# Two transposes moved to DMA, one copy moved to POOL and one multiply-add moved to DVE in a quantised FFN kernel

### Which function is being tuned?

```python
def cond(v, q, W3, b3, W2, b2):
    q_emb = relu(q @ W3 + b3)
    v_sum = sum(v, axis=1, keepdims=True)
    x = (N * v + v_sum) * q_emb[:, None, :]        # N = 32 tokens
    return relu(x @ W2 + b2)

def quant(x):
    s = 127 / clip(max(abs(x), axis=-1), 1e-5)
    return clip(round(x * s), -128, 127) / s

def ffn(x, w13, w2, norm_w):                       # hidden size 704
    x1, x3 = split(quant(x) @ w13.T)
    gated = relu(x1) ** 2 * x3
    inner = gated * rsqrt(mean(gated ** 2) + 1e-5) * norm_w
    return quant(inner) @ w2.T

out = x + ffn(cond(x, cond_1024, W3, b3, W2, b2), w13, w2, norm_w)
```

### What does the change do?

Three things are done together. The rounded hidden rows of tiles 6 and later are turned by a DMA transpose instead of PE, and ACT copies them from SBUF instead of PSUM. In steps 6 to 29, the copy of the turned gated rows of tile s-2 into `iqT` is taken from ACT and is put at the end of POOL's step s, behind `inv2` of tile s. DVE follows its token sum with a multiply-add in place on the x tile (N times x plus the sum), and POOL makes `zT` with a single product instead of two passes and a small product. The queue that issues the transposes also waits for `iqT` of two tiles back before it turns gated rows.

```diff
--- before.py
+++ after.py
@@ -113,13 +113,11 @@
         w2_hi = sb("w2_hi", [P, CHUNKS, D], F32R)
         w2_lo = sb("w2_lo", [P, WHOLE, D], F32R)
         qemb = sb("qemb", [P, KD, B])
-        qemb_n = sb("qemb_n", [P, KD, B])
 
 
         x_res = sb("x_res", [P, 4, D])
         xT = sb("xT", [P, X_SLOTS, KD, PER, N])
         total = sb("total", [P, 2, KD, PER])
-        total_q = sb("total_q", [P, 2, KD, PER])
         zT = sb("zT", [P, UNROLL, KD, PER, N])
         hb = sb("hb", [P, 2, D])
 
@@ -134,6 +132,8 @@
         gq = sb("gq", [P, 2, 2 * TURNS * P], I8)
 
         turned = sb("turned", [P, 2, TURNS, P], I16)
+
+        turned_hidden = sb("turned_hidden", [P, 2, P], I16)
         iqT = sb("iqT", [P, 2, CHUNKS, P], F32R)
         y = sb("y", [P, 4, D])
 
@@ -180,7 +180,6 @@
         shifted_ready = sem("shifted_ready")
         qemb_ps_ready = sem("qemb_ps_ready")
         qemb_ready = sem("qemb_ready")
-        qemb_n_ready = sem("qemb_n_ready")
         w13_rounded = [[sem(f"w13_rounded{part}_{bank}") for bank in range(2)] for part in range(PARTS)]
         w13_split = [[sem(f"w13_split{part}_{bank}") for bank in range(2)] for part in range(PARTS)]
         w2_rounded = sem("w2_rounded")
@@ -190,8 +189,6 @@
         x_res_last_loaded = [sem(f"x_res_last_loaded{j}") for j in range(2)]
         y_stored = [sem(f"y_stored{j}") for j in range(2)]
         total_ready = sem("total_ready")
-        total_q_ready = sem("total_q_ready")
-        xq_ready = sem("xq_ready")
         zT_ready = sem("zT_ready")
         h_ready = sem("h_ready")
         hb_ready = sem("hb_ready")
@@ -216,6 +213,8 @@
         gq_ready = sem("gq_ready")
         turn_g_ready = sem("turn_g_ready")
         turned_ready = [sem(f"turned_ready{j}") for j in range(2)]
+        turned_hidden_ready = [sem(f"turned_hidden_ready{j}") for j in range(2)]
+        copy_asked = sem("copy_asked")
         turn_asked = sem("turn_asked")
         iqT_ready = sem("iqT_ready")
         out_ready = sem("out_ready")
@@ -238,6 +237,7 @@
         LAST = TILES - 1 + DOWN_BEHIND
         LOOP_FROM, LOOP_TO = 6, TILES - 2 - SUM_AHEAD
         DMA_FROM, DMA_TO = 2, TILES - 2
+        HIDDEN_DMA_FROM = LOOP_FROM
 
         class Tile:
 
@@ -310,6 +310,15 @@
                 engine.wait_ge(turned_ready[t.j], (t.i * (UNROLL // 2) + (t.c // 2 + 1) - DMA_FROM // 2) * 16)
             else:
                 engine.wait_ge(turn_g_ready, turns_before(t))
+
+        def hidden_by_dma(t):
+            return not isinstance(t.i, int) or t.index >= HIDDEN_DMA_FROM
+
+        def wait_turned_hidden(engine, t):
+            if hidden_by_dma(t):
+                engine.wait_ge(turned_hidden_ready[t.j], (t.i * (UNROLL // 2) + (t.c // 2 + 1) - HIDDEN_DMA_FROM // 2) * 16)
+            else:
+                done(engine, turn_h_ready, t)
 
         def slot(t):
             return t.j if t.ahead(2).live else t.j + 2
@@ -364,8 +373,17 @@
                 if t.live:
                     done(sp, y_ready, t)
                     sp.dma_start(out_t[bass.ds(t.index, 1), :, :], y[:, slot(t), :]).then_inc(y_stored[t.j], 16)
+                t = s.ahead(ROUND_AHEAD)
+                if t.live and hidden_by_dma(t):
+                    done(sp, hq_ready, t)
+                    sp.sem_inc(turn_asked, 1)
+                    sp.dma_start_transpose(turned_hidden[:, t.j, :], hq[:, t.j, :].bitcast(I16)).then_inc(turned_hidden_ready[t.j], 16)
                 t = s.ahead(-1)
                 if t.live and by_dma(t):
+                    if not t.before(DMA_FROM + 2):
+
+                        done(sp, iqT_ready, t.ahead(-2))
+                        sp.sem_inc(turn_asked, 1)
                     done(sp, gq_ready, t)
                     sp.sem_inc(turn_asked, 1)
                     sp.dma_start_transpose(turned[:, t.j, :, :], gq[:, t.j, :].bitcast(I16)).then_inc(turned_ready[t.j], 16)
@@ -395,39 +413,24 @@
                                pattern=[[-1, P]], channel_multiplier=1).then_inc(ident_ready, 1)
 
 
+            def leave_turn_by_pool(t):
+
+                wait_turned(pool, t)
+                done(pool, out_ready, t.ahead(-2))
+                pool.sem_inc(copy_asked, 1)
+                pool.tensor_copy(out=iqT[:, t.j, :, :].rearrange("p (k b) n -> p k b n", b=2),
+                                 in_=turned[:, t.j, :, :].rearrange("p k n -> p (k n)").bitcast(I8).rearrange("p (k n b) -> p k b n", k=TURNS, b=2)).then_inc(iqT_ready, 1)
+
             def scale_x(t):
 
                 batches = bass.ds(t.index * PER, PER)
                 if t.first_is(1):
-                    pool.wait_ge(qemb_n_ready, 1)
-                if not t.before(SCALE_AHEAD + DOWN_BEHIND):
-
-
-                    done(pool, gq_mostly_ready, t.ahead(-SCALE_AHEAD - 1))
-                x_loaded(pool, t)
+                    pool.wait_ge(qemb_ready, 1)
+                done(pool, shifted_ready, t)
                 done(pool, h_ready, t.ahead(-UNROLL))
-                pool.tensor_tensor(zT[:, t.q, :, :, :], xT[:, t.q, :, :, :], qemb_n[:, :, batches].unsqueeze(3).to_broadcast([P, KD, PER, N]),
-                                   ALU.mult).then_inc(xq_ready, 1)
-                done(pool, total_ready, t)
-                pool.tensor_tensor(total_q[:, t.j, :, :], total[:, t.j, :, :], qemb[:, :, batches], ALU.mult).then_inc(total_q_ready, 1)
-                done(pool, xq_ready, t.ahead(-1))
-                done(pool, total_q_ready, t.ahead(-1))
-                if t.first_is(1):
-                    done(pool, zT_ready, t.ahead(-1))
-                pool.tensor_tensor(zT[:, t.q, :, :, :], zT[:, t.q, :, :, :], total_q[:, t.j, :, :].unsqueeze(3).to_broadcast([P, KD, PER, N]),
-                                   ALU.add).then_inc(zT_ready, 1)
-
-            def leave_turn_by_pool(t):
-
-                wait_turned(pool, t)
-                done(pool, out_ready, t.ahead(-2))
-                done(pool, iqT_ready, t.ahead(-1))
-                pool.tensor_copy(out=iqT[:, t.j, :, :].rearrange("p (k b) n -> p k b n", b=2),
-                                 in_=turned[:, t.j, :, :].rearrange("p k n -> p (k n)").bitcast(I8).rearrange("p (k n b) -> p k b n", k=TURNS, b=2)).then_inc(iqT_ready, 1)
-
-            pool.wait_ge(qemb_ready, 1)
-            done(pool, zT_ready, Tile(0, 0))
-            pool.tensor_scalar(qemb_n[:], qemb[:], float(N), None, ALU.mult).then_inc(qemb_n_ready, 1)
+                pool.tensor_tensor(zT[:, t.q, :, :, :], xT[:, t.q, :, :, :], qemb[:, :, batches].unsqueeze(3).to_broadcast([P, KD, PER, N]),
+                                   ALU.mult).then_inc(zT_ready, 1)
+
             scale_x(Tile(0, 1))
             scale_x(Tile(0, 2))
             scale_x(Tile(0, 3))
@@ -464,6 +467,11 @@
                     pool.tensor_tensor(inv2[:, t.q:t.q + 1], steps[:, t.j, 0:1], powers[:, t.j, 1:2], ALU.mult).then_inc(inv2_ready, 1)
                 if s.before(DOWN_BEHIND):
                     scale_x(s.ahead(SCALE_AHEAD))
+                if not s.before(LOOP_FROM) and s.ahead(2).live:
+                    leave_turn_by_pool(s.ahead(-TURN_BEHIND))
+                if s.first_is(LOOP_FROM - 1):
+
+                    done(pool, iqT_ready, s.ahead(-TURN_BEHIND))
 
             run(pool, step)
 
@@ -583,7 +591,8 @@
                 if cond.live:
                     condition(cond)
                 if s.ahead(TURN_AHEAD).live and not filling:
-                    turn_hidden(s.ahead(TURN_AHEAD))
+                    if not hidden_by_dma(s.ahead(TURN_AHEAD)):
+                        turn_hidden(s.ahead(TURN_AHEAD))
                 turned_tile = s.ahead(-TURN_BEHIND)
                 turn_late = turned_tile.live and s.first_is(TILES)
                 if turned_tile.live and not s.first_is(TILES + 1) and not by_dma(turned_tile) and not turn_late:
@@ -626,12 +635,16 @@
             def hidden_normed(t):
 
                 scale_known(act, t)
-                done(act, turn_h_ready, t.ahead(-2))
+                if not t.before(2):
+                    wait_turned_hidden(act, t.ahead(-2))
                 act.activation(hq[:, t.j, :], hb[:, t.j, :], ACT.Relu, scale=scale_of(t)).then_inc(hq_ready, 1)
 
             def leave_turn_hidden(t):
-                done(act, turn_h_ready, t)
-                act.activation(xqT[:, t.j, :, :], turn_h.bitcast(I8).rearrange("p (n k) -> p k n", k=KD), ACT.Copy).then_inc(xqT_ready, 1)
+                wait_turned_hidden(act, t)
+
+                done(act, x3_ready, t.ahead(-2))
+                pairs = turned_hidden[:, t.j, :] if hidden_by_dma(t) else turn_h
+                act.activation(xqT[:, t.j, :, :], pairs.bitcast(I8).rearrange("p (n k) -> p k n", k=KD), ACT.Copy).then_inc(xqT_ready, 1)
 
             def leave_turn(t):
                 wait_turned(act, t)
@@ -690,7 +703,6 @@
 
                 full = not s.before(LOOP_FROM) and s.live and not s.first_is(TILES - 2)
                 if full:
-                    leave_turn(s.ahead(-TURN_BEHIND))
```

(24 more changed lines are left out.)

### What does the profiler show before the change?

One profiled execution on the slowest core, in us unless ns is written; L12 is line 12 of the kernel. 1 busy time (PEld: TensorE's weight loads), 2 busy tenths in 40 slices (PEclk: granted clock), 3 DMA queues, 4 the chain that ended last, 5 costly groups with the idle time before them and its releaser, 6 DMA issues.

```text
span 176.1 us, 4154 instructions
## 1 busy us (share of the span) xinstructions
PE 167.3 (95%) x1055; PEld 154.0 (87%) x1055; DVE 146.8 (83%) x343; ACT 138.0 (78%) x267; POOL 117.4 (67%) x235
## 2 busy tenths in 40 slices
PE   7999987999989999999999999999999999999573
PEld 2578876999989999999999999999999999999573
DVE  1787998989699999998889889888888987788952
ACT  2288978898689888888988888888889888897630
POOL 1579975988747887778767758586767683336630
PEclk9999999999999999999999999999999999999979
DMA  5992210223434434333334333433333332233521
GB/s 148 325 378 80 60 32 4 66 72 115 112 89 112 113 84 126 88 95 105 97 101 112 99 103 112 112 100 99 93 99 89 104 82 67 75 86 86 151 80 60
DMA packets 26637, 18.52 MB, mean 105 GB/s; under 512 B 13313, under 2 KB 25474, under 8 KB 26626
## 3 DMA queue, kind: packets, MB, share of 16 engines
q1 hardware_dynamic: 26626, 18.40, 36.4%
HBM read 11.44 MB, written 4.19 MB: 89 GB/s over the span
## 4 chain that ended last, share of the span: by engine, by line
PE 65%; ACT 3%; DVE 3%; DMA 2%; issue 2%; DVEq 0%; ACTq 0%; SPq 0%
PE ps_x L514 33%; PE ps_out L563 19%; PE ps_h L496 10%; DMA turned<-gq 2%; PE ps_x L563 2%; ACT iqT L641 1%; DVE y L831 1%; PE ps_turn_h L504 1%; DVE gq L819 1%; DVE gq L812 1%; ACT r L681 0%; DVE g L756 0%; ACT rr L684 0%; ACT gg L701 0%; ACT hq L630 0%
## 5 line engine op out<-in xcount | busy, mean ns | idle before, releaser
L514 PE MATMUL ps_x<-w_hi,xqT 128*128 128x352 f32 x256 | 82.7, 325 | 0.7 <-ACT xqT L634 0.7
L514 PE MATMUL ps_x<-w_lo,xqT 128*128 128x352 f32 x256 | 82.0, 322 | 0.0
L514 PEld LDWEIGHTS ps_x<-w_hi,xqT 128*128 128x128 f32 x256 | 48.1, 188 | 1.8 <-ACT xqT L634 1.6
L514 PEld LDWEIGHTS ps_x<-w_lo,xqT 128*128 128x128 f32 x256 | 48.1, 188 | 0.0
L563 PE MATMUL ps_out<-w_hi,iqT 128*128 128x256 f32 x174 | 45.1, 296 | 0.5 <-DVE y L831 0.5
L459 POOL TENSOR_TENSOR powers<-squares,exponents 128x3 f32<-128x3 f32 x32 | 28.3, 883 | 18.0 <-DVE squares L744 15.8
L563 PEld LDWEIGHTS ps_out<-w_hi,iqT 128*128 128x128 f32 x174 | 32.9, 189 | 3.7 <-issue 0.8
L563 PE MATMUL ps_out<-w_lo,iqT 128*128 128x256 f32 x145 | 35.8, 282 | 0.0
L731 DVE SCALAR_TENSOR_TENSOR g<-ps_x,squares,rr 128x704 f32<-128x704 f32 x31 | 29.4, 949 | 7.0 <-ACT rr L684 6.7
L496 PE MATMUL ps_h<-w2c_sb,zT 128*128 128x256 f32 x128 | 34.2, 391 | 0.9 <-DVE squares L783 0.9
L812 DVE SCALAR_TENSOR_TENSOR gq<-g,powers,normw_rows 128x512 int8<-128x512 f32 x64 | 32.9, 554 | 1.9 <-POOL powers L459 1.7
(11 more groups left out here) (80 smaller groups left out, 187.0 us busy)
## 6 DMA issues: line engine op xcount, KB each, us to landing
x_res<-x SPq DMA_DIRECT2D x32, 128.0 KB, 2.2
out<-y SPq DMA_DIRECT2D x32, 128.0 KB, 2.0
xT<-x_turned SPq DMA_DIRECT2D x31, 128.0 KB, 2.3
w_raw<-w SPq DMA_DIRECT2D x4, 352.0 KB, 6.3
w_raw<-w SPq DMA_DIRECT2D x2, 384.0 KB, 6.0
turned<-gq SPq DMA_TRANSPOSE x28, 2.3
normw_rows<-norm_w SPq DMA_DIRECT2D x1, 352.0 KB, 6.3
head_sb<-head SPq DMA_DIRECT2D x1, 321.0 KB, 3.2
```

The source lines that it names most:

```text
L514: last = pe.matmul(ps[:, bank, 0:HB], xqT[:, t.j, k, :], w[:, part, bank, k, :], start=(n == 0), stop=(n == len(parts) - 1))
```

### How long did it take before?

| what | value |
|---|---|
| time, median of 3 runs | 179.46 us (177.21 to 179.48) |
| time of the profiled execution | 177.87 us |
| its span, first to last instruction | 176.1 us |
| PE busy | 167.3 us (95%) |
| DVE busy | 146.8 us (83%) |
| ACT busy | 138.0 us (78%) |
| POOL busy | 117.4 us (67%) |
| mean granted TensorE clock | 0.990 |
| PE's share of the chain that ended last | 65% |
| share of `turn_hidden` (L504) in that chain | 1% |

### Faster or slower?

New time over old: 1.149, so slower.

The kernel after takes 206.08 us (median; 203.98 to 210.79) against 179.19 us before: 1.149 times as long, with an interval of 1.135 to 1.163. Some 27 us are added. The profiled execution took 206.39 us and its span is 204.2 us at a granted clock of 0.992, as against 0.990 in the profile before, so the clock has no part in it.

A forecast was written before the change was run, and what follows sets the result against it. PE bounds the kernel before at 4.84 us a step; after, a loop of 10.85 + 0.1 + 1.4 = 12.35 us for two steps, 6.2 us each, adds 24 x 1.35 = 32 to 179: 211 us, range 201 to 221.

The forecast's parts named there:

- its own terms: iqT on POOL: inv2's end 9.75 us after step start, multiply-add 0.45, copy 0.96, less DVE's waits 0.35; some 10.85 us.
- the forecast's terms: Start of powers on POOL: 7.93 us after step start, plus DVE's multiply-add 0.45 us, less DVE's waits 0.35 us.
- the two things that the forecast said would add to the time: A longer copy on POOL beside a busy DVE, or a lower granted clock on an idling PE; no size given.

### Why the forecast of a slowdown held, and where its steps were off

**The main cause.** The change puts POOL's copy of the turned gated rows into `iqT` for tile s-2 last in POOL's step s, behind `powers` and `inv2`, which wait for DVE's peak of tile s. PE's next down product needs that copy. So a chain closes over two steps: down product, up products, `r`, `rr`, gate, rounding, peak, `powers`, `inv2`, copy, down product. In the trace of the kernel after one turn takes 11.78 us (down product at 96.24, up products at 97.60, `powers` at 105.72, copy at 107.15, next down product but one at 108.02), so a step takes 5.9 us, where PE alone needed 4.84 us before. Over 24 steps with the copy in that place 24 x (5.91 - 4.84) = 26 us, and 27 us were measured (206.08 against 179.19 us). PE's idle time for this copy is 24.4 us on the page. With nothing but this copy moved, in the kernel before, the time was 202.31 us in one run: 26 us more than that kernel's 175.54 and 176.51 us at the same granted clock of 1.000, so this one part is enough for nearly all of the loss. The transpose queue's new wait for `iqT` is not the cause: with that wait kept and the copy on ACT, the hidden turns on PE and only the multiply-add moved, a step took 4.82 us.

**The place, not the engine.** With POOL's copy first in its step and the multiply-add left out (a part of the computation is missing then), the kernel took 176.72 us, 1.0035 times the kernel before (0.9993 to 1.0076), and no wait of PE for `iqT` was left. The rival reading, that POOL is too slow for the copy wherever it stands, falls: its copy takes 0.82 us in the kernel after, as long as ACT's 0.84 us, and even the 0.96 us that it takes first in the step hold nothing up on PE. The Trainium skill's page PSUM — Partial Sum Buffer, section "Engine vs sequencer instructions", states that the queues of ScalarE, VectorE and GpSimdE are strict FIFO. The trace of the kernel after agrees: the copy starts at 107.15, as `inv2` ends (107.00 and 0.19 us long), though the transpose of the rows that it reads was issued at 97.28, and such a transpose lands after 2.3 us.

**What was right in the forecast.** It named this chain, as two steps long, and summed it to 12.35 us, with 32 us in all and 211 us as the result. The direction and the cause hold, and the 206.08 us lie within its 201 to 221 us.

**What was mis-sized.** The loss per step was put at 1.35 us, measured 1.07. The forecast had `iqT` ready 10.85 us after a step's first up product (its own terms add up to 10.81); the trace has it at 107.97 - 97.60 = 10.37 us. It took `inv2` with the 0.53 us of the row before, where it takes 0.19 us now, and the copy with 0.96 us, where it takes 0.82. These two make the 0.48 us, while smaller differences either way cancel (`powers` starts 8.12 us after the up product, where the forecast's terms give 8.03). Both rows had been read beside DVE's rounding of gated rows: that `inv2` from 98.72, while the rounding ran from 98.47 to 99.48, and the only copy on POOL in the kernel before from 161.35, while a piece of the rounding ran from 161.53 to 162.45. That the company made them longer fits the collision told below; for `inv2` no run tests it.

**What was seen too simply.** The forecast let `powers`, and so the copy, wait for the peak alone. In the kernel after the peak's pass starts at 104.60 and takes 0.96 us, and POOL itself is busy up to 105.62 with `zT` and the small sum `squares`, which it can only begin once DVE's multiply-add is through. Two ways of the same length end there within 0.1 us, so by these rows a faster peak alone would have gained next to nothing. With only the copy moved, POOL's own two passes of `zT` stood ahead of `powers` in the same way: POOL waited for the peak 4 times in 80 us (4.6 us), and 13 times for the rounding that lets the first pass start (14.6 us), and the step was 5.87 us all the same. A chain that closes once a step also lay close by: DVE makes `y` from a down product ahead of the peak in its order. In the kernel after the last down matmul before 104 us starts at 103.40 and takes 0.28 us, and `y` starts at 104.20, so that chain had only some 0.5 us to spare in a step of 5.9.

**What did not show.** The forecast said in passing that taking the hidden turn off PE and the copy off ACT would alone gain 2 to 4 us. It was nowhere seen as a gain of that size. One turn moves from PE to DMA, that of the hidden rows (26 tiles); the gated rows are turned by DMA 28 times in either kernel. With the copy back on ACT and the rest of the change kept, the kernel took 188.84 us: the hidden transpose stands ahead of the gated one in the queue and waits for `hq` (the rounded hidden rows), which on ACT stands behind the copy, which waits for the gated transpose of the step before, 5.05 us round. With the hidden turns back on PE as well it took 178.32 us, 1.006 times the kernel before (0.996 to 1.016). And with the hidden turns on DMA, the copy first on POOL and no multiply-add it took 1.0035 times the kernel before (0.9993 to 1.0076). There PE needs 2.20 to 2.24 us from the conditioning product to the next up product, where it needed 2.28 with the turn in between, so the turn was worth some 0.06 us a step, an estimated 1.5 us over 26 tiles. But the conditioning product now starts only 0.15 us after DVE's `squares` (96.62 and 96.77), where it started 1.3 us after them before (95.58 and 96.90): DVE sets the step at 4.88 us, where PE had set it at 4.84. Neither of the two things that the forecast said would add to the time showed: POOL's copy was shorter than reckoned, and the granted clock of the profiled execution was 0.992 against 0.990, though one of the four executions ran at 0.967 and took 210.79 us.

**Behind the first bound a second.** With POOL's copy moved to the front of its step and all else kept, the time is 189.39 us. The chain is open, PE does not wait for `iqT`, but DVE is full: the multiply-add brings 0.46 us a step (5.34 us, and 4.88 with it left out), and the last piece of the gated rows takes 0.92 us beside POOL's copy, 0.34 us in the kernel after, where that copy is over before it starts.

### What carries over to other kernels?

Before moving an instruction to an engine with more idle time, look at what stands ahead of it there in program order, and at who needs its result: idle time does not help when the instruction queues behind a wait that itself hangs on its consumer. Write the chain down from the consumer back to itself, divide its length by the number of steps it spans, and compare that with the bound engine's time per step. Then ask which chain or engine is next: here putting the copy first on POOL, or back on ACT, reached only some 189 us, because DVE or the transpose queue stood right behind.

### What did the runs show of the hardware that was not expected?

POOL's copy from SBUF and DVE operations with two operands in SBUF hold each other up. In the kernel with the copy first, the 128x128 piece of the gated rows started 0.19 us into POOL's copy, took 0.92 us instead of 0.34, and ended 0.15 us after the copy (96.30 against 96.15). With two copies in a row the second took 1.32 us instead of 0.82 beside the rounding of the gated rows, which took 1.57 instead of 1.17 and ended 0.14 us after that copy (105.97 against 105.83). The gate, which reads one operand from PSUM, took 0.95 us beside a copy (from 100.86, the copy from 101.26 to 102.08), as it does in the kernel before, where the copy runs on ACT. The Trainium skill's page SBUF — State Buffer, section "SBUF: two separate sides", says that VectorE and GpSimd share a port pair, as an exclusive lock for a whole instruction, which VectorE wants when it has two inputs in SBUF. By that rule the late piece ends just behind the copy, and the trace agrees with its 0.15 us; the lock itself no row here shows.

A transpose by DMA also holds its queue: with the copy back on ACT, the issue of a hidden transpose took 1.13 us in the row of the queue, and the gated one behind it started 1.38 us after it (101.00 and 102.38), so the order of waits in that queue is an order of work too.
